# Regrouping the key split and layer statistics at the front, and moving two evictions and a row sum at the end, of a graph layer with a routed feed-forward

**Trace summary.** One profiled execution on the slowest core, in us unless ns is written; L12 is line 12 of the kernel. 1 busy time (PEld: TensorE's weight loads), 2 busy tenths in 40 slices (PEclk: granted clock), 3 DMA queues, 4 the chain that ended last, 5 costly groups with the idle time before them and its releaser, 6 DMA issues.

```text
span 531.7 us, 8502 instructions
## 1 busy us (share of the span) xinstructions
PE 488.0 (92%) x3147; PEld 411.5 (77%) x3147; DVE 399.6 (75%) x708; ACT 291.6 (55%) x567; POOL 227.6 (43%) x182
## 2 busy tenths in 40 slices
PE   5997979999999999999989937999999999999992
PEld 3676658888888888888778725798998989899982
DVE  5897786889988988882477824736888879687994
ACT  2666675455454454554344332829485674949540
POOL 6797811789534443344117670000315040422454
PEclk9999999999999999999898968999999999999997
DMA  8600038000000000000535535340435270625011
GB/s 223 151 2 1 1 89 231 1 1 1 1 0 1 1 1 1 2 0 1 167 110 133 137 78 164 120 159 0 115 110 171 52 233 25 201 69 170 15 37 22
DMA packets 33920, 39.86 MB, mean 75 GB/s; under 512 B 9643, under 2 KB 29372, under 8 KB 33878
## 3 DMA queue, kind: packets, MB, share of 16 engines
q1 hardware_dynamic: 23558, 32.54, 20.8%
q0 software_dynamic: 9744, 6.24, 4.8%
q10 hardware_dynamic: 576, 0.52, 0.4%
HBM read 25.76 MB, written 15.00 MB: 77 GB/s over the span
## 4 chain that ended last, share of the span: by engine, by line
PE 68%; DVE 9%; ACT 3%; issue 3%; POOL 1%; DMA 1%; POOLq 0%; SPq 0%; DVEq 0%; ACTq 0%
PE PS L958 27%; PE PS L912 6%; PE PS L1141 5%; PE PS L1143 5%; PE PS L1142 5%; PE PS L1127 4%; PE PS L1129 4%; PE PS L1128 4%; PE PS L1110 1%; PE PS L995 1%; POOL dispatched_rows L591 1%; DVE stats L1486 1%; PE PS L1064 1%; DVE hid_lo L1580 1%; ACT hid L792 1%
## 5 line engine op out<-in xcount | busy, mean ns | idle before, releaser
L958 PE MATMUL PS<-YS,A 125*125 125x512 f32 x625 | 158.8, 402 | 1.4 <-ACT A L668 1.4
L668 ACT ACTIVATE A<-PS 125x500 fp32r<-125x500 f32 (+1 forms) x175 | 89.9, 598 | 80.9 <-PE PS L912 80.9
L958 PEld LDWEIGHTS PS<-YS,A 125*125 125x125 f32 x625 | 111.5, 186 | 26.1 <-ACT A L668 1.8
L602 POOL DMA_INDIRECT out<-yb,tok_i x32 | 51.2, 1601 | 156.7 <-issue 89.3
L1141 PE MATMUL PS<-w_hi,hid_hi 128*123 128x256 f32 x256 | 73.0, 285 | 0.0
L1143 PE MATMUL PS<-w_hi,hid_lo 128*123 128x256 f32 x256 | 71.9, 281 | 0.0
L1142 PE MATMUL PS<-w_lo,hid_hi 128*123 128x256 f32 x256 | 71.8, 280 | 0.0
L792 ACT ACTIVATE hid<-PS,b1c 128x492 f32<-128x492 f32 x64 | 42.9, 670 | 48.9 <-PE PS L1129 47.1
L1580 DVE TENSOR_TENSOR hid_lo<-hid,hid_hi 128x492 fp32r<-128x492 f32 x64 | 42.7, 668 | 35.9 <-ACT hid_hi L797 35.7
L557 POOL TENSOR_TENSOR acc<-acc,dev 125x512 f32<-125x512 f32 x23 | 37.2, 1616 | 69.3 <-ACT dev L707 69.1
L1316 DVE TENSOR_TENSOR OHV<-vT,lane_v 128x3150 bf16<-128x3150 bf16 x25 | 64.6, 2583 | 0.0
(11 more groups left out here) (212 smaller groups left out, 849.5 us busy)
## 6 DMA issues: line engine op xcount, KB each, us to landing
raw<-in_L_ffn_w SPq DMA_DIRECT2D x16, 1024.0 KB, 7.8
dispatched_rows<-empty SPq DMA_DIRECT2D x8, 469.0 KB
G<-dispatched_rows SPq DMA_DIRECT2D x8, 469.0 KB
XY<-in_x SPq DMA_DIRECT2D x5, 560.0 KB
out<-XY SPq DMA_DIRECT2D x5, 448.0 KB
out<-yb,tok_i POOLq DMA_INDIRECT x32, 6.5
dispatched_rows<-XY,slot_i POOLq DMA_INDIRECT x25, 4.0
dispatched_rows<-empty SPq DMA_DIRECT2D x8, 46.1 KB
```

The lines of the kernel that those rows point to most:

```text
L602: pool.indirect_dma_start(out=out, out_offset=bass.IndirectOffsetOnAxis(ap=tok_i[:, e % 2, j:j + 1], axis=0), in_=yb[:, e % 2, j, :], in_o ...
L668: act.activation(A[(t + 1) % 2][:, :, c[0] * CN:(c[0] + n) * CN].rearrange("p q (c w) -> p c q w", w=CN), PS[0:NP, count_bank(t, s), 0:n * ...
L958: mm = pe.matmul(o, A[(t + 1) % 2][:, q, :], YS[:, q].rearrange("p c d -> p (c d)"), start=(i == 0), stop=(i == NT - 1))
```

**Old kernel.**

| what | value |
|---|---|
| median, lowest, highest of 3 | 533.35, 531.8, 533.46 us |
| profiled execution | 533.46 us, span 531.7 us |
| busy TensorE / VectorE / ScalarE / GpSimd | 488.0 / 399.6 / 291.6 / 227.6 us |
| chain that ended last | PE 68%, DVE 9%, ACT 3% |
| granted TensorE clock 24 to 48 us, 48 to 52, 52 to 56, 56 to 68 | 1.00, 0.86, 0.71, 1.00 |
| last gather of edge keys | issued at 21.59 us, 4.3 us median to landing |
| TensorE idle before the closing matmuls of tile 17 | 1.11 us |

**Reference program.**

```python
edge_index = jnp.stack([src, dst])           # 50000 edges, sorted by dst; 3125 nodes, 256 features
x = x + gnn(layernorm(x))                    # gnn: z = segment_sum(dinv[row]*dinv[col]*(h @ W)[row], col) + b
                                             #      + h @ self_w + bias; batch norm over nodes, relu, + h
x = x + ffn(layernorm(x))                    # ffn: 8 experts, top 1, capacity 1.25
...
hmid = jax.nn.relu(jnp.einsum('ecd,edf->ecf', buf, w1) + b1[:, None, :])
ybuf = jnp.einsum('ecf,efd->ecd', hmid, w2) + b2[:, None, :]
y_tok = ybuf[idx, pos_g] * (prb * kept)[:, None]
y = jnp.nan_to_num(y, nan=0.0, posinf=10000.0, neginf=-10000.0)
```

**Patch.** At the front the word plane is turned at tile 6 and not 8, the row and value planes at tile 9 and not 11; VectorE runs the first key pass ahead of the low part of tile 6, the statistics of group 3 after tile 9, and the degree reciprocal after the last reciprocal of the layernorm. At the end VectorE and not ScalarE evicts the last two tiles of expert 6, and the row sum and reciprocal of expert 7 come after their finishing steps.

```diff
-        W_AT, RV_AT, DEG_AT, BUILD_AT = 8, 11, 14, 17
-        ROOTS = {1: 1, 4: 2, 6: 3, 15: 4}
+        W_AT, RV_AT, DEG_AT, BUILD_AT = 6, 9, 14, 17
+        ROOTS = {1: 1, 4: 2, 9: 3, 14: 4}
...
-                if t == W_AT:
+                if t == W_AT + 1:
                     act.wait_ge(w_turned, 1)
...
                 hidden(e)
-                if e == NX - 1:
-                    for j in range(2, 4):
-                        take_result(e - 1, j)
...
             low_hT(5)
-            norms(3)
             rstd_of(2)
-            low_hT(6)
-            low_hT(7)
+
             dve.wait_ge(spans_gathered, 16 * CG)
             link(dve.tensor_tensor(ku[:], kg[:], ...))
             link(dve.tensor_scalar(ku[:], ku[:], ...))
-            low_hT(8)
             link(dve.tensor_scalar(kt[:], ku[:], ...))
             link(dve.tensor_scalar(kw_bf[:], kt[:], ...))
             dve.sem_inc(w_split, 1)
-            rstd_of(3)
+            low_hT(6)
             link(dve.scalar_tensor_tensor(out=ks[:], ...))
-            low_hT(9)
+            low_hT(7)
             link(dve.tensor_scalar(kt[:], ks[:], ...))
             link(dve.tensor_scalar(kq[:], kt[:], ...))
-            low_hT(10)
+            low_hT(8)
             dve.scalar_tensor_tensor(out=kr_bf[:], ...)
             dve.scalar_tensor_tensor(out=kv_bf[:], ...).then_inc(v_split, 1)
-            low_hT(11)
+            low_hT(9)
+            norms(3)
+            low_hT(10)
+            rstd_of(3)
             dve.wait_ge(wT_ready, 1)
             for w in range(CN):
                 ins = dve.tensor_scalar(OHW[:, :, w], wT[:], ...)
...
-                if w >= 2:
+                if w >= 1:
                     low_hT(10 + w)
             norms(4)
             low_hT(15)
-            dve.wait_ge(degsqrt, 1)
-            dve.reciprocal(dinv[:], sqdeg[:]).then_inc(dinv_ready, 1)
-            dve.tensor_reduce(found[:], ...).then_inc(found_ready, 1)
-            low_hT(16)
             rstd_of(4)
...
+            dve.wait_ge(degsqrt, 1)
+            dve.reciprocal(dinv[:], sqdeg[:]).then_inc(dinv_ready, 1)
+            dve.tensor_reduce(found[:], ...).then_inc(found_ready, 1)
+            low_hT(16)
...
+            def take_result(e, j):
+                then(dve.tensor_scalar(yb[:, e % 2, j], result(e, j), prb[:, e % 2, j:j + 1], None, ALU.mult))
+                dve.sem_inc(y_copied, 1)
...
-                elif f == 6:
-                    probabilities(e)
+            for j in range(2, 4):
+                take_result(e - 1, j)
             finish(e - 1, 2, 4)
+            probabilities(e)
             tokens(e)
```

More of the change, by code:

```diff
@@ L1294, in _ @@
             low_hT(15)
-            dve.wait_ge(degsqrt, 1)
-            dve.reciprocal(dinv[:], sqdeg[:]).then_inc(dinv_ready, 1)
-            dve.tensor_reduce(found[:], PS[0:NP, W_BANK, 0:NT], AX_X, ALU.add).then_inc(found_ready, 1)
-            low_hT(16)
             rstd_of(4)
@@ L1304, in _ @@
             dve.tensor_scalar(rstd1[:], rstd[:], 1.0, None, ALU.add).then_inc(nmr_ready, 1)
+            dve.wait_ge(degsqrt, 1)
+            dve.reciprocal(dinv[:], sqdeg[:]).then_inc(dinv_ready, 1)
+            dve.tensor_reduce(found[:], PS[0:NP, W_BANK, 0:NT], AX_X, ALU.add).then_inc(found_ready, 1)
+            low_hT(16)
             def onehot_tile(t):
```

**Predicted.** It took TensorE to bound most of the span and VectorE the tail after the last matmul. 533.35 + 0.6 (front) + 1.7 (tail) gave about 535.6 us, range 532.8 to 538.0.

**After the run.** Slower: a run takes 0.88% more time than it did.

The kernel after the change took 536.74 us (median of 11 runs, 534.14 to 539.86) where the kernel before took 533.08 us (median of 11, 530.16 to 535.28). The ratio is 1.0088 with a 95% interval of 1.0069 to 1.0107, so it is slower by 3.7 us by the medians and 4.7 us by the ratio (3.7 to 5.7). The profiled execution has a span of 536.4 us against 531.7 us.

A forecast was written before the change was run, and what follows sets the result against it.

The forecast's parts named there:

- The tail costs 1.7 us, all on the path: Kernel end: VectorE's added evictions and late row sum cost 0.95 + 0.4 + 0.4 = 1.7 us, since VectorE held the last tile.
- ScalarE's late eviction: Last expert: ScalarE's first eviction needs the reciprocal and moves behind it by 0.5 us, entered as 0.4 in the sum.
- two evictions on VectorE: Tail: VectorE does both evictions itself after its last hid_lo, each about 0.47 us, 0.95 us together.
- row sum, reciprocal and the eviction that waits for them: Last expert: row sum and reciprocal (0.4 us) used to fit in a wait; ScalarE's eviction behind them adds 0.4 us.
- TensorE stalls by about 2.8 us at tile 6: Front: key pass can't start much before 25.9, low tile 6 ends near 29.1, so TensorE stalls about 2.8 us.
- The moved statistics give VectorE the time back by tile 10: Front: moving the layernorm statistics (2.1 us) gives VectorE the lost time back by tile 10.
- The old waits shrink: Front: TensorE's waits before tile 17 and before the first count matmuls (1.36 us) shrink, as VectorE's work ahead is conserved.
- the clock drop, worth about 1 us: Front: the clock drop after the old stalls (0.86, then 0.71) cost about 1 us and may vanish or move.
- front in sum +0.6 us: Whole front: new stall, shrunken waits and clock drop together make the kernel 0.6 us slower.
- The contrary case: Whole kernel: waits near 49 to 51 us close, clock stays full, tail under 1 us, giving 531.5; chance of faster 0.13.

The follow-up runs named there:

- filling the stall: Front of the change alone plus 14 unread matmuls on TensorE ahead of the wait for tile 6's low part: 533.78 us against 533.24, ratio 1.0018.

**Why the prediction was mostly right, and where it was off.**

**The main cause.** The largest part of the loss is at the end. In the kernel before, VectorE works with no gap above 0.1 us from the low part of the last hidden rows (hid_lo) to the last add, 14.19 us. The change put two evictions (copies of results out of PSUM) into this chain, and behind them a row sum and a reciprocal that ScalarE's next eviction waits for. With the tail changed alone the stretch grew to 16.30 us, and the kernel took 535.27 us against 533.13. In the kernel after the stretch is 16.39 us. This is 2.2 us of a loss of 3.7 us by medians, 4.7 by the ratio. The front is the second part: changed alone it cost 1.1 us by medians and 1.5 by the ratio, and it gave this back when the low parts of tiles 6 and 7 were put ahead of the key pass again (533.06 us against 533.13).

**"The tail costs 1.7 us, all on the path."** The mechanism was right, the size was short by 0.5 us. The prediction's own terms add up to 1.75. The third of them, ScalarE's late eviction, is given as 0.5 us in its text and as 0.4 in its sum; it is 0.4 here. The terms, from the two traces:

| term | predicted | measured |
|---|---|---|
| two evictions on VectorE | 0.95 | 1.11 |
| the six finishing steps of expert 6 behind them | 0 | 4.13 - 3.59 = 0.54 |
| row sum, reciprocal and the eviction that waits for them | 0.8 | 1.00 - 0.20 = 0.80 |
| the four tiles of expert 7 | 0 | 9.42 - 9.67 = -0.25 |
| sum | 1.75 | 2.20 |

The mis-sized terms are the first two; the fourth gave 0.25 us back. A single eviction takes 0.48 us on VectorE and 0.475 us on ScalarE, but VectorE also waits for each to finish before the next. The finishing steps grew since one multiply took 0.90 us and not 0.43; before, a multiply of the next tile had such a slow one (0.93 us). All the slow steps in the two tails overlap GpSimd's issue of a scatter (the multiply of 0.90 us runs from 515.85 to 516.75, the issue from 515.09 to 516.50), but other steps overlap one and are not slow. What slows them was not tried. The Trainium skill, page "VectorE: DVE Perf Modes", section Specifications, says that VectorE sits closer to SBUF and ScalarE closer to PSUM; here the two engines' evictions are equal within 0.01 us, so the place of the engine was not the loss, its place on the path was.

**"TensorE stalls by about 2.8 us at tile 6, since the keys can't be split before 25.9 us."** Right: the pass began at 26.17, the stall was 3.22 us, and 3.06 with the front changed alone.

**"The moved statistics give VectorE the time back by tile 10."** This step failed. With the front changed alone the low part of tile 6 came 3.3 us later than before, that of tile 10 came 4.0 us later (36.27 against 32.28), and that of tile 16 still 3.2 us later (47.38 against 44.20). Only at tile 17 was it 1.2 us (49.82 against 48.66). Between these two VectorE had stood idle for 1.53 us before, waiting for ScalarE's square root of group 4, and the change asks for that root a tile earlier.

**"The old waits shrink, the clock drop, worth about 1 us, goes away or moves to the new stall; front in sum +0.6 us."** Half right. The wait before tile 17 (1.11 us) went, the one before the first count matmuls did not shrink (1.36 us before, 1.45 us after). The drop did move: 0.68 in the window behind the new stall, and 1.00 where it had been 0.71. The first count matmuls were put 1.0 to 1.7 us later; they came 3.3 us later in the kernel after, where the clock had dropped, and 53.01 - 51.22 = 1.8 us later in the front alone, where it had not. The size was low: the front alone cost 1.1 to 1.5 us (0.2 to 2.8). The 1 us for the drop had no working behind it, so that the front's sum came out as near as it did is partly luck.

**What makes up for the stall.** Not VectorE's order alone: the clock has a share. From the first count matmuls to the first aggregation matmuls it is 16.3 us in all five profiles in which group 3's statistics were moved, and the clock is 1.00 in every window from 52 to 68 us. In the three with the old front it is 17.9, 18.3 and 19.4 us, with the clock down to 0.63, 0.71 and 0.50 in the window from 52 to 56 us. So six of the eight profiles begin aggregation between 69.12 and 69.51 us, those with a stall of 3.1 us and a full clock behind it among them, since the old front loses its lead in its own drop. No profile has the old front at full clock, so none shows the stall to be free. The two that begin late had the longer drops: the kernel after at 70.80, 1.5 us behind the front alone, and it was 1.5 us behind it already at the first count matmuls (54.53 against 53.01); and the tail changed alone on the old front, at 70.78. Where the clock had dropped, matmuls started 0.42 us apart (32.07 to 32.49) instead of 0.24 (34.04 to 34.28). The Trainium skill, page "TensorE: Matmul & The Clock Gate", section What's actually happening, gives the clock two states, 1.2 and 2.4 GHz; by that the 0.68 of a window is a mean of stretches at either, and the spacings here agree.

**What stays open.** Of the 2.5 us that the profiled kernel after had lost ahead of its tail, 1.3 were there at the start of aggregation and 1.7 at its last long row (247.61 against 245.92); the last 0.8 came in the batch norm and routing, which the change does not touch and where the clock wanders in both kernels. It is not shown where the front's 1.1 to 1.5 us arise. A lower clock is not the answer as far as means tell: the front alone ran at a mean granted clock of 0.971, as did the kernel before beside it, and filling the stall left 0.5 to 1.0 us (nothing to 2.0). By the ratio the tail alone (1.2 us) and the front alone (1.5 us) add up to 2.7 us, 2.0 us short of the 4.7 of the whole change; by medians it is 2.1 and 1.1 against 3.7. The recorded clocks account for part of that gap. The kernel after had a mean of 0.967 over its 36 executions, and the kernel before 0.971 and 0.972 beside the experiments. With one slope fitted for all 154 recorded executions (2.6 us less for 0.01 more clock), the estimates at equal clock are 3.0 us for the whole change, 1.5 for the tail alone and 1.3 for the front alone, each good to about 0.5 us. The halves then nearly add up, and some 1 us goes with the lower clock of the kernel after. This is a correlation, and why its clock was lower was not tried.

**The forecast as a whole.** 535.6 us was forecast against a median of 536.74, inside the range of 532.8 to 538.0, and slower as said. The loss was set too low, 2.25 us against 3.7 to 4.7: 0.5 us of that is the tail, 0.5 to 0.9 the front as timed alone, and the rest belongs to neither half by itself. The contrary case wanted full clock near 50 us and a tail under 1 us. In the kernel after the clock was full there and one of the two waits was gone, but the tail cost 2.2 us.

**What to carry to other kernels.**

At the end of a kernel find the engine whose instructions follow each other without a gap, and move nothing onto it: 1.1 us of evictions that ScalarE had done beside the chain cost 1.6 us here, and a 0.4 us row sum that had sat in a wait for ScalarE cost 0.5 us more when it was put behind the chain. In a long front, don't price a stall by its length: a new wait of TensorE of 3.1 us did not delay the aggregation stage in an execution whose clock held, as the old order lost about as much in a stretch with a lower clock, and the regrouping still cost 1.1 to 1.5 us over ten executions. Two executions of the same front began that stage 1.5 us apart, as the clock had dropped in one of them, so one execution on either side does not tell what a regrouping is worth.

**What the runs showed of the hardware that was not expected.**

The granted clock after the same stall differs from one execution to the next: 0.68 in the profile of the kernel after, behind a stall of 3.22 us, and 1.00 in the profile with the front changed alone, behind one of 3.06 us. In the other profiles a stall of 3.10 us was followed by 0.60 and one of 2.69 us by 1.00, so these four do not tell whether the last tenths of the stall or something else made the difference. The mean granted clock of an execution goes with its time, within one kernel: 36 executions of the kernel after had a mean of 538.34 us where that clock was 0.964 or less (13 of them) and 535.95 us where it was 0.972 or more (8). The slowest, 539.86 us, had 0.957, and the fastest, 534.14 us, had 0.972.
